# A two-layer block over 8 cores: token mixing read straight from PSUM, and a reordered second phase

## The edit

Six things change together.

- `mix` no longer forms h - h_prev. ScalarE writes (1-mu_r) h and (1-mu_k) h from PSUM, shifted by one token (`hr`, `hk`, two buffers each instead of four of `hr`), and VectorE makes each product in one operation that reads h in PSUM. The PSUM bank is so held until the mixing is done.
- The order on VectorE: `h_apply` stands ahead of `z_tile(w, 0)`, and the statistics of the second norm stand behind all z tiles (`z_stats`), each behind a `q_max`.
- `out_apply` of window w moves into `kf_relu` of window w+1, behind tiles 3 to 6.
- `h_transpose` starts before c_tile 2 instead of four of them in a row; in window 6 it starts before c_tile 0, and the u tiles of window 7 go between the second and third tile of the W_k product.
- `q_window(0)` stands ahead of the second phase on TensorE and is interleaved with it on ScalarE and VectorE.
- The loads of mu_r, mu_k and bo wait until 16 k tiles are done.

```diff
 sync_program
+        e.wait_ge(kmm, 16)
         e.dma_start(out=mur[:], ...)      # then muk, bo_b
 tensor_program, h_transpose
             if c >= 2:
-                e.wait_ge(htv, 8 * w + c - 1)
+                e.wait_ge(mixc, 8 * w + c - 1)
 tensor_program, kf_window
                 if m < 2:
-                    e.wait_ge(htv, 8 * w + 7 + m)
+                    e.wait_ge(mixc, 8 * w + 7 + m)
...
                 if m == 1 and q_left is not None:
                     q_transpose(q_left, 3)
+                    if q_left == NW - 1:
+                        for j in range(8):
+                            u_tile(q_left, j)
 tensor_program, order
+        q_window(0)
         g_transpose(0)
         for c in range(8):
             if c < 7:
                 g_transpose(c + 1)
+            if c == 0:
+                q_transpose(0, 3)
             m_product(c)
-        q_window(0)
-        q_transpose(0, 3)
...
-            c_tile(w, 0)
-            c_tile(w, 1)
-            if w + 1 < NW:
-                for c in range(4):
-                    h_transpose(w + 1, c)
-            for j in range(2, 8):
+            for j in range(8):
+                if w + 1 < NW and j == h_from(w):      # 0 for window 6, else 2
+                    h_transpose(w + 1, 0)
+                    h_transpose(w + 1, 1)
                 c_tile(w, j)
-                if w + 1 < NW and j < 6:
-                    h_transpose(w + 1, j + 2)
+                if w + 1 < NW and 0 <= j - h_from(w) < 6:
+                    h_transpose(w + 1, 2 + j - h_from(w))
 scalar_program, h_evict
-            if n >= 4:
-                e.wait_ge(mixc, n - 3)
-            e.activation(hr[c % 4][:, 0:1], hl[(w + 1) % 2][:, c:c + 1], ACT.Copy, ...)
+            if n >= 2:
+                e.wait_ge(mixc, n - 1)
+            before = hl[(w + 1) % 2][:, c:c + 1]
+            e.activation(hr[c % 2][:, 0:1], before, ACT.Copy, scale=omr[:, c:c + 1], ...)
+            e.activation(hk[c % 2][:, 0:1], before, ACT.Copy, scale=omk[:, c:c + 1], ...)
             e.wait_ge(htm, n + 1)
             e.activation(hl[w % 2][:, c:c + 1], bank(c % 2)[:, T - 1:T], ACT.Copy, ...)
-            e.activation(hr[c % 4][:, 1:T + 1], bank(c % 2), ACT.Copy, scale=1.0, ...)
+            e.activation(hr[c % 2][:, 1:T + 1], bank(c % 2), ACT.Copy, scale=omr[:, c:c + 1], ...)
+            e.activation(hk[c % 2][:, 1:T + 1], bank(c % 2), ACT.Copy, scale=omk[:, c:c + 1], ...)
 scalar_program, kf_relu
+                if m >= 3 and m < 7 and w:
+                    out_apply(w - 1, m - 3)
 vector_program, mix
-            e.tensor_tensor(dd[c % 2][:], now, before, ALU.subtract).then_inc(vdd, 1)
...
-            e.wait_ge(vdd, n + 1)
-            e.scalar_tensor_tensor(xr..., dd[c % 2][:], mur[:, c:c + 1], before, ALU.mult, ALU.add)
-            e.scalar_tensor_tensor(xk..., dd[c % 2][:], muk[:, c:c + 1], before, ALU.mult, ALU.add)
+            e.scalar_tensor_tensor(xr..., h, mur[:, c:c + 1], hr[c % 2][:, 0:T], ALU.mult, ALU.add)
+            e.scalar_tensor_tensor(xk..., h, muk[:, c:c + 1], hk[c % 2][:, 0:T], ALU.mult, ALU.add)
 vector_program, order of a window (window 6 is like it, with its mixes ahead of its z tiles)
-            z_tile(w, 0)
             if w + 1 < NW:
                 h_apply(w + 1)
+            z_tile(w, 0)
             z_tile(w, 1)
             mix(w + 1, 0)
             mix(w + 1, 1)
-            z_tile(w, 2)
-            mix(w + 1, 2)
...
+            for j in range(2, 8):
+                z_tile(w, j)
+                mix(w + 1, j)
+            for t in range(NT):
+                if w + 2 < NW:
+                    q_max(w + 2, t)
+                z_stats(w, t)          # bn_stats and bn_aggr, before inside z_tile
```

More of the change, by code:

```diff
@@ L82, in build_nc @@
     qT = bf("qT", 152, 8 * T)
-    hr = [f32(f"hr{i}", 160 + 2.0625 * i, T + 1) for i in range(4)]
+    hr = [f32(f"hr{i}", 160 + 4.125 * i, T + 1) for i in range(2)]
+    hk = [f32(f"hk{i}", 162.0625 + 4.125 * i, T + 1) for i in range(2)]
     qn = [bf(f"qn{i}", 177 + 2 * i, D) for i in range(2)]
@@ L86, in build_nc @@
     ka = bf("ka", 189, 8 * T)
-    dd = [f32(f"dd{i}", 197 + 2 * i, T) for i in range(2)]
     bo_b = f32("bo_b", 201, D)
@@ L100, in build_nc @@
     muk = tiny("muk_sb", 8)
+    omr = tiny("omr", 8)
+    omk = tiny("omk", 8)
     nm = tiny("nm", NS)
@@ L117, in build_nc @@
     ve2 = [tiny(f"ve2{i}", NT) for i in range(2)]
+    nm2 = [tiny(f"nm2{i}", NT) for i in range(2)]
     rs2 = [tiny(f"rs2{i}", NT) for i in range(2)]
@@ L210, in store @@
                             in_=xw[w % 3][:, t * D:(t + 1) * D]).then_inc(sto[w % 3], 16)
+        e.wait_ge(kmm, 16)
+        e.dma_start(out=mur[:], in_=mur_h.rearrange("(c p) -> p c", p=128),
+                    allow_slow_non_contiguous=True).then_inc(lsm, 16)
+        e.dma_start(out=muk[:], in_=muk_h.rearrange("(c p) -> p c", p=128),
+                    allow_slow_non_contiguous=True).then_inc(lsm, 16)
+        e.dma_start(out=bo_b[:], in_=bo_h.rearrange("(o d) -> o d", o=1).to_broadcast([128, D])
+                    ).then_inc(lsm, 16)
         e.wait_ge(gsa, 4)
@@ L317, in gpsimd_program @@
         for w in range(NW):
-            if w >= 1 and w + 1 < NW:
+            if 1 <= w < NW - 1:
                 rstd1(w + 1)
+                if w + 2 < NW:
+                    e.wait_ge(hap, NT * (w + 2))
+                    add_bo(w + 2)
             rstd2(w, 0)
@@ L323, in gpsimd_program @@
             rstd2(w, 1)
-            if w >= 1 and w + 2 < NW:
-                add_bo(w + 2)
     def tensor_program(e):
@@ L401, in g_transpose @@
             if c < 2:
-                e.wait_ge(tev, NS)
+                e.wait_ge(qex, 3)
             elif c % 2 == 0:
@@ L417, in m_product @@
             for h in range(2):
-                if c < 2:
-                    e.wait_ge(gac, 2 * NS)
+                if c == 0:
+                    e.wait_ge(qex, 4)
+                elif c == 1:
+                    e.wait_ge(qev, 4)
                 elif h == 0:
@@ L442, in q_tile @@
                 if w == 0:
-                    e.wait_ge(mea, 7)
-                    e.wait_ge(mev, 7)
+                    e.wait_ge(gac, 2 * NS - 2)
                 elif w == 1:
-                    e.wait_ge(qex, NT)
+                    e.wait_ge(mea, 8)
+                    e.wait_ge(mev, 8)
                 else:
@@ L461, in q_transpose @@
             e.wait_ge(qex, n + 1)
-            if t >= 2 or w == 1:
+            if t >= 2:
                 e.wait_ge(qev, n - 1)
             elif w == 0:
+                e.wait_ge(gac, 2 * NS)
+            elif w == 1:
                 e.wait_ge(mea, 8)
@@ L489, in u_tile @@
                 e.wait_ge(qev, NT * w + t + 1)
-            if j < 2:
+            if j < 2 and w == 0:
+                e.wait_ge(gta, 4)
+                e.wait_ge(gtv, 4)
+            elif j < 2:
                 e.wait_ge(qex, NT * w + 3)
@@ L584, in tensor_program @@
         q_window(1)
-        for c in range(4):
-            h_transpose(0, c)
+        h_transpose(0, 0)
+        h_transpose(0, 1)
         q_transpose(1, 3)
@@ L589, in tensor_program @@
             u_tile(1, j)
-            if j < 4:
-                h_transpose(0, 4 + j)
+            if j < 6:
+                h_transpose(0, 2 + j)
         for w in range(NW):
             kf_window(w, w + 1 if 1 <= w < NW - 1 else None)
-            if 1 <= w < NW - 1:
+            if 1 <= w < NW - 2:
                 for j in range(8):
                     u_tile(w + 1, j)
-            c_tile(w, 0)
-            c_tile(w, 1)
-            if w + 1 < NW:
-                for c in range(4):
-                    h_transpose(w + 1, c)
-            for j in range(2, 8):
+            for j in range(8):
+                if w + 1 < NW and j == h_from(w):
+                    h_transpose(w + 1, 0)
+                    h_transpose(w + 1, 1)
                 c_tile(w, j)
-                if w + 1 < NW and j < 6:
-                    h_transpose(w + 1, j + 2)
+                if w + 1 < NW and 0 <= j - h_from(w) < 6:
+                    h_transpose(w + 1, 2 + j - h_from(w))
             if w + 2 < NW:
@@ L684, in h_evict @@
             if c == 0 and w == 0:
-                e.wait_ge(hli, 1)
+                e.wait_ge(hli, 3)
                 e.wait_ge(mev, 8)
@@ L688, in h_evict @@
                 e.wait_ge(htv, 8 * w)
-            if n >= 4:
-                e.wait_ge(mixc, n - 3)
-            e.activation(hr[c % 4][:, 0:1], hl[(w + 1) % 2][:, c:c + 1], ACT.Copy, bias=0.0,
-                         scale=1.0)
+            if n >= 2:
+                e.wait_ge(mixc, n - 1)
+            before = hl[(w + 1) % 2][:, c:c + 1]
+            e.activation(hr[c % 2][:, 0:1], before, ACT.Copy, bias=0.0, scale=omr[:, c:c + 1])
+            e.activation(hk[c % 2][:, 0:1], before, ACT.Copy, bias=0.0, scale=omk[:, c:c + 1])
             e.wait_ge(htm, n + 1)
@@ L695, in h_evict, with out_apply @@
                          scale=1.0)
```

(133 more changed lines are left out.)

30 lines of the change are left out of this document (11 added, 19 removed).

## What the kernel has to compute

```python
# per batch element; x: [4096, 1024]
q = softmax(x @ Wq, axis=-1)
k = softmax(x @ Wk, axis=-2)            # over the tokens
ctx = k.T @ (x @ Wv) / sqrt(64)
h = layernorm(x + (q @ ctx / 1024) @ Wo + bo)

h_prev = concat([0, h[:-1]])            # the token before
xr = mu_r * h + (1 - mu_r) * h_prev
xk = mu_k * h + (1 - mu_k) * h_prev
r  = sigmoid(xr @ W_r.T)
ka = square(relu(xk @ W_k.T))
out = layernorm(h + r * (ka @ W_v.T))
```

## Baseline

| | before |
|---|---|
| time, median of 3 runs | 1032.78 us (1032.39 to 1034.13) |
| profiled execution | 1031.04 us |
| its span on the slowest core (core 6) | 1029.4 us |
| mean granted TensorE clock of that core | 0.963 |
| TensorE busy | 930.1 us (90%) |
| VectorE busy | 638.7 us (62%) |
| ScalarE busy | 347.5 us (34%) |
| GpSimd busy | 143.6 us (14%) |
| TensorE idle before L334, the first k products, until weights land | 17.0 us |
| TensorE idle before L510, h_transpose, put down to issue (no releaser seen) | 25.8 us in 19 stretches |
| TensorE idle before L376, L425 and L408, at the end of phase one and in phase two | 4.0, 3.0 and 1.7 us |

### Its profile

The page is one execution under the profiler, slowest core; times in us unless marked ns, Lnnn a source line. Parts: engine busy times, 40 slices in busy tenths (PEclk is TensorE's granted clock), DMA queues, the critical chain, the costliest instruction groups (busy, mean ns, idle before and its releaser), DMA issues.

```text
span 1029.4 us, 14323 instructions; the slowest of 8 cores (1021.7 to 1029.4 us)
## 1 busy us (share of the span) xinstructions
PE 930.1 (90%) x4672; PEld 445.0 (43%) x4672; DVE 638.7 (62%) x1018; ACT 347.5 (34%) x729; POOL 143.6 (14%) x142
## 2 busy tenths in 40 slices
PE   4699999999989997899999999999899899899695
PEld 1244444444435443344444444444445444344242
DVE  0366641666652359487388589578669668838734
ACT  0334433444442322234323423513514413342322
POOL 4000100000003313000000400400400310400100
PEclk9799999999999998899999999999999999999898
DMA  8979594896224202001601601501420230110202
GB/s 120 153 110 168 87 166 77 130 145 96 42 70 174 44 1 41 0 1 42 164 1 43 164 0 42 139 26 42 82 83 28 49 129 1 41 42 1 82 1 83
DMA packets 39881, 74.87 MB, mean 73 GB/s; under 512 B 3840, under 2 KB 20224, under 8 KB 39808
## 3 DMA queue, kind: packets, MB, share of 16 engines
q0 software_dynamic: 28368, 39.85, 25.9%
q1 hardware_dynamic: 11440, 34.09, 9.1%
HBM read 97.00 MB, written 16.78 MB: 111 GB/s over the span
## 4 chain that ended last, share of the span: by engine, by line
PE 62%; DVE 21%; issue 10%; ACT 4%; DMA 2%; POOL 1%; DVEq 1%; ACTq 0%; POOLq 0%
PE pd L376 11%; PE pd L524 10%; PE pd L495 10%; PE pd L348 9%; PE pd L454 7%; DVE xw L908 4%; DVE dd L879 4%; DVE th L903 3%; PE pd L542 3%; PE pd L555 3%; DVE xk L887 3%; PE pd L425 3%; PE pd L391 3%; DMA wk_sb<-wk 2%; DVE bs L912 2%
## 5 line engine op out<-in xcount | busy, mean ns | idle before, releaser
L524 PE MATMUL pd<-xk,wk_sb 128*128 128x512 bf16 x512 | 120.6, 398 | 25.5 <-DVE xk L887 12.9
L376 PE MATMUL pd<-xn,kn 128*128 128x512 bf16 x512 | 123.2, 385 | 4.0 <-ACT kn L626 4.0
L495 PE MATMUL pd<-m_sb,qT 128*128 128x512 bf16 x512 | 117.7, 391 | 5.7 <-DVE xw L844 5.7
L542 PE MATMUL pd<-wr_sb,xr 128*128 128x512 bf16 x512 | 122.1, 382 | 0.0
L555 PE MATMUL pd<-wv_sb,ka 128*128 128x512 bf16 x512 | 121.0, 379 | 0.0
L454 PE MATMUL pd<-wq_sb,xq 128*128 128x512 bf16 x512 | 116.1, 383 | 1.0 <-DVE xw L844 1.0
L348 PE MATMUL pd<-xt,wk_sb 128*128 128x512 bf16 x448 | 105.7, 379 | 0.0
L894 DVE TENSOR_TENSOR ka<-ka 128x512 bf16<-128x512 bf16 x64 | 47.0, 752 | 90.6 <-ACT ka L704 90.5
L714 ACT ACTIVATE th<-pd 128x512 f32<-128x512 f32 x64 | 38.2, 597 | 174.2 <-PE pd L542 174.2
L795 DVE SCALAR_TENSOR_TENSOR g_acc<-g_acc,al,pd 128x512 f32<-128x512 f32 x112 | 83.5, 747 | 14.8 <-PE pd L376 1.7
L524 PEld LDWEIGHTS pd<-xk,wk_sb 128*128 128x128 bf16 x512 | 51.1, 101 | 90.5 <-issue 37.8
(11 more groups left out here) (79 smaller groups left out, 1061.3 us busy)
## 6 DMA issues: line engine op xcount, KB each, us to landing
xw<-x SPq DMA_DIRECT2D x32, 512.0 KB, 5.9
out<-xw SPq DMA_DIRECT2D x32, 512.0 KB, 3.5
xn<-x POOLq DMA_DIRECT2D x8, 1024.0 KB, 10.9
xq<-xT POOLq DMA_DIRECT2D x8, 1024.0 KB, 13.4
xt<-xT POOLq DMA_DIRECT2D x7, 1024.0 KB, 18.7
wk_sb<-wk POOLq DMA_DIRECT2D x8, 256.0 KB, 17.6
wavT_sb<-wavT POOLq DMA_DIRECT2D x1, 2048.0 KB, 23.4
wo_sb<-wo POOLq DMA_DIRECT2D x1, 2048.0 KB, 35.3
```

What stands on the lines that cost most here:

```text
L376: m = e.matmul(bank(4 + 2 * (s % 2) + h), kn[s % 2][:, t * 128:(t + 1) * 128], xn[w % 2][:, t * D + 512 * h:t * D + 512 * (h + 1)], start= ...
L495: m = e.matmul(bank(2 + h), qT[:, d * T + 128 * t:d * T + 128 * (t + 1)], m_sb[:, d * D + 512 * h:d * D + 512 * (h + 1)], start=(d == 0), ...
L524: i = e.matmul(bank(m % 2), wk2[:, k * D + 128 * m:k * D + 128 * (m + 1)], xk[:, k * T:(k + 1) * T], start=(k == 0), stop=(k == 7))
L542: m = e.matmul(bank(4 + j % 2), xr[w % 2][:, k * T + 128 * t:k * T + 128 * (t + 1)], wr[:, k * D + 512 * h:k * D + 512 * (h + 1)], start=( ...
```

## Forecast, written ahead of the run

TensorE was taken to bound the kernel, with only 99 us of idle time and its slow stretches to win; savings of 67 us less 9 us of new waits made net -58 us, 975 us, range 955 to 998.

## Measured

The edit saved 6.4% of the run time.

The changed kernel takes 967.14 us (median of 4 runs, 964.56 to 969.61) against 1032.59 us for the kernel before (1031.97 to 1034.13): a ratio of 0.9364, 95% interval 0.933 to 0.9398, or 65.5 us less. Times are medians of the fast executions; one of four of the kernel with the new order and the old mixing, and one of four of the kernel with h_apply and two output writes undone, took 1126 and 1121 us with four cores at a mean granted clock near 0.83, and are left out.

What follows compares the result with a forecast made beforehand.

Steps and rivals of the forecast that it cites:

- the idle time of TensorE is what can be won: Whole kernel: TensorE is busy 930.1 of 1029.4 us, so only 99 us of idle and its slow stretches can be won.
- VectorE is what it waits for: Window phase: TensorE waits mostly for VectorE, busy 29.17 of 30 us while TensorE works 20.55; the change removes 50.9 us of subtraction.
- 84 us of the idle lay in the window phase: Window phase, where the change acts: some 84 us of TensorE's idle, 58 us in named waits and 25.8 us more.
- 25.8 us before the h transposes: Window phase, ahead of the h transposes: 25.8 us taken as TensorE idle, of which 14 us would go.
- The term for the clock: Stretches where idle time went and the clock was down (0.52 at 970 to 975 us, 0.89 at 390 to 420): -4 us.
- The other idle terms: h_apply -13, output writes -11, mixing waits -9, other named waits -8, second phase -6, first loads -2, new waits +9 us.
- The moves of h_apply and of the output writes: Window phase: two c tiles cover the norm, -13 of 14.6 us; output writes leave the head of the ReLUs, -11 of 12.6.
- the 9 us for held banks: Window phase: new waits cost +9 us, from banks held through transpose, ScalarE and VectorE, and output writes between ReLUs.
- The two waits for the last mixing: Window phase: the two mixing waits of 12.9 us would shrink by 9 us.
- the remaining small waits of the window phase: Window phase: of the other 18 us of named waits, 8 us would go.
- The second phase and the loads: Second phase, covered by q of window 0: -6 of 8.7 us; first loads, with 0.5 MB less beside them: -2 us.
- The rival case, engines locked by the held bank: Window phase: each of 56 transposes stalls 1.5 us more, +84 against -67, for 1050 us; chance of slower 0.03.

## Review

### Why the forecast was right in the whole and wrong in two terms that nearly cancelled

The forecast was 975 us, 58 us faster; the kernel came out at 967.1, 65.5 us faster. The direction and the range held.

The main cause: TensorE, which does the same 4672 matmuls, waits less for VectorE. As it waits less, its granted clock also stays higher. In the profiles its idle time fell from 99.3 to 58.8 us and its busy time from 930.1 to 904.5 us, while the mean granted clock rose from 0.963 to 0.988. Time short of the full clock was 0.037 of 1029.4 us, 38.1 us, and is now 0.012 of 963.3 us, 11.6 us; the difference of 26.5 us is about the 25.6 us of busy time. These are figures of the slowest cores, and not all of the busy time was time gained: up to the first W_k product the matmuls took 4.8 us less than before, but that stretch had taken 35.9 us on every core, with matmuls of 20.3 to 23.4 us, because VectorE set its pace. No run held the clock fixed. The runs show two halves of the change that nearly add up. The new mixing alone brought 25.9 us (1006.7 us), and the new order with the old mixing, the second phase and the loads included, 35.6 us (997.0 us); that is 61.5 of the 65.5. Of the order's share, 11.3 us belong to the second phase and the first loads together (978.4 us with both undone).

Step by step:

- The forecast said that the idle time of TensorE is what can be won, and that VectorE is what it waits for. Right: with the old mixing put back, a W_v product waited for VectorE's gate once in each of windows 1 to 5, 20.5 us in all.
- It said that 84 us of the idle lay in the window phase: 58 us of named waits and 25.8 us before the h transposes, of which 14 would go. This step failed by a misreading. The 25.8 us are listed for the line and count its weight loads too, which run in a queue of their own; the weight-load engine is idle between loads while matmuls run. Before the change the waits of the matmuls sum to 88.5 us, and with 10.3 us behind the last matmul (1019.1 to 1029.4 us) they are the 99.3 us but for 0.5; 68.5 us of it lay behind the first h transpose. There was no such idle time of the matmuls, and the entry hardly moved (25.3 us after).
- The term for the clock was -4 us; measured, the same matmuls took 25.6 us less on the slowest core, of which at most some 21 us can have shortened the kernel, as said above. This is the term that failed most: the forecast had put nearly no price on slow matmuls.
- These two errors nearly cancel, which was luck: 14 us too much and 21.6 us too little. The other idle terms summed to -40 us (13, 11, 9, 8, 6 and 2 less, 9 more); measured, the idle time fell by 40.5.
- Within that sum the parts were off. The moves of h_apply and of the output writes were to bring 24 us, less a part of the 9 us for held banks. Both waits did vanish (14.6 to 1.5 us, 12.6 us to none), but a wait of 17.1 us for the bank took their place. With h_apply and two of four output writes put back in windows 0 to 5 the kernel took 972.7 us, 5.5 us more, and windows 1 to 5 only 0.8 us more. What the forecast missed is what the bank waits for: 12.8 of the 17.1 us fall in windows 1 to 5, each time while GpSimd adds the bias and two gate operations of VectorE take 2.40 and 2.07 us instead of 0.69. In window 0, which holds the bank in the same way but has no bias add, TensorE did not wait at all, and with window 6 put back into the order of the other windows no transpose in it waited for its bank either. No run took the add out of the changed kernel, so how much of the 12.8 us it costs is not shown.
- The two waits for the last mixing fell by 11.1 us where 9 were forecast; the remaining small waits of the window phase (7.7, 5.7 and 4.5 us) fell to 1.6 us for the q transposes, so 16 us went where 8 of 18 were to go.
- The second phase and the loads were to bring 6 and 2 us; undoing both cost 11.3 us. The sizes of these two terms were off. The waits of the second phase and at the end of the first fell from 8.7 to 6.7 us only, and the largest, at the end of phase one, stayed (4.0 and 4.2 us). The wait for the first weights fell from 17.0 to 13.7 us, and was 18.9 us with both undone.
- The rival case, engines locked by the held bank at 1050 us, did not come. No wait for the bank was longer than 2.6 us: ScalarE and VectorE pass a tile in 1.6 and 1.4 us while TensorE has a product tile of 3.5 us for each transpose.

What the mixing gained was in part a collision that the forecast had not seen. In the kernel before, one subtraction took 6.98 us, from 387.51 to 394.49, while GpSimd added the bias from 384.68 to 393.94 us. The new product has one input in PSUM and ran beside the same GpSimd add in 0.75 us. Three lines of the timeline before, by engine, and then two of the timeline after:

```profile
384.68 9.26 POOL L289 TENSOR_TENSOR xw<-xw,bo_b 128x1024 f32<-128x1024 f32 x4
```

```profile
387.51 6.98 DVE L879 TENSOR_TENSOR dd<-hr 128x512 f32<-128x512 f32 x1 [1.38 <-ACT hr L696]
394.59 0.75 DVE L885 SCALAR_TENSOR_TENSOR xr<-dd,mur_sb,hr 128x512 bf16<-128x512 f32 x1
```

```profile
374.48 9.29 POOL L295 TENSOR_TENSOR xw<-xw,bo_b 128x1024 f32<-128x1024 f32 x4
```

```profile
378.24 0.75 DVE L905 SCALAR_TENSOR_TENSOR xr<-pd,mur_sb,hr 128x512 bf16<-128x512 f32 x1 [2.32 <-ACT hk L710]
```

With the bias add cut to one column, the kernel before took 1025.0 us, 7.6 us less, and 31.2 instead of 35.9 us for this stretch; so 4.7 of the 9.6 us that the new mixing wins there can come from the collision. The Trainium skill, SBUF — State Buffer, section "SBUF: two separate sides", says that a VectorE operation with two SBUF inputs and a GpSimd operation that reads SBUF take one shared port pair as an exclusive lock, so that the later one blocks fully. By that rule a product with one input in PSUM is free of it, and the trace agrees: 0.75 us beside the add, against 6.98.

What stays open: of the general order, the place of the statistics, the place of the bias add and the order of the transposes were not tried apart. They hold a large share: windows 1 to 5 took 405.4 us with the new mixing alone and 391.6 us with the whole change, of which the two moves tried brought 0.8 us, and window 6 fell from 73.5 to 63.1 us without its special order. The bias add is a part of the change too: GpSimd now makes it right behind h_apply, ahead of its work for the second norm, which has one operation less.

### What to carry to other kernels

Price a wait of TensorE by its length and by the slow matmuls behind it: one wait of 3.2 us was followed by matmuls that took 3.0 us more on the slowest core and 1 to 2 us more on the others. Slow matmuls count only where TensorE sets the pace; in a stretch that another engine paces they fill time that would have been waited. Before summing idle time, check that it adds up: waits of the matmuls plus the tail must give the span less the busy time, and the idle time of the weight loads must stay out. When two moves in an order each remove a wait, ask which wait is next in line; undoing them shows what they were worth. And when an operation of GpSimd moves, look at what VectorE runs beside it: the new waits of 2.6 us in windows 1 to 5 all fall beside the bias add.

### What the runs showed of the hardware

VectorE operations with both large inputs in SBUF stood still while GpSimd added out of SBUF, and the operations hit moved with the place of the add. With the add cut to one column none was long: the squares took at most 0.43 us and the subtractions at most 0.69 us. Before, it was the squares, 752 ns on average with a longest of 2.57 us; after, the squares took 425 ns and the gate's second operation (L928) 1014 ns with a longest of 2.40 us. The first subtraction waited through the rest of one GpSimd add and the two that followed it, the gate operations for about one each; the runs don't say why.

A ScalarE eviction of 128x512 took 595 ns with constants and 690 ns with its scale in SBUF, one value for each partition, so about 95 ns more. The Trainium skill, ScalarE: Activation LUTs, section "What ACT_TABLE_LOAD costs", puts such an operand at about 93 ns; the trace agrees.
